# Fused recurrent attention and top-2 mixture of experts: the moving columns of the matmuls are read in another order

### Which function is being tuned?

```python
def attn(x):                       # x is (8, 1024, 256), layernormed by the caller
    h = rmsnorm(x, gamma)
    q, kv, a = split(h @ w_qkva.T, 3)
    a = sigmoid(a)
    y = scan(y_t = a_t * y_(t-1) + kv_t)      # along the 1024 positions
    return q * y

def ffn(x):                        # 8 groups of 1024 tokens, 8 experts, H = 1368
    logits = x @ router_w          # top-2 gating, capacity 256 per group and expert
    dispatch, combine = gating_top2(logits)
    xe = dispatch.T @ x            # per expert 8 * 256 = 2048 rows of 256
    hidden = gelu(xe @ w0[e]) * (xe @ w1[e])
    return combine @ (hidden @ wo[e])

x = x + attn(layernorm(x))
x = x + ffn(layernorm(x))
```

### What does the change do?

The tiles `xThi` and `xTlo` now hold each row of 512 columns as two halves of 256 with 32 unused columns behind each half, and begin 16 columns further on in memory. The instructions that write them write the two halves in one instruction. A projection or up matmul reads four columns (16 bytes) of the first half, four of the second, four of the first, and so on, and writes its PSUM columns in the same order, so that each result stands where it stood. For the first of the two halves of a group (projection) and the first two of the four tiles (up), the runs of four are taken from the last to the first. A down matmul reads the runs of four of its 256 columns in steps of four runs (run 0, 4, 8, ..., then 1, 5, ...), and writes in that order. The up matmuls of the last chunk work on 128 weight columns in place of 88; the 40 more rows of the result are not read by anything.

```diff
+def lines(ap):
+    return ap.rearrange("p (i q c) -> p q i c", q=4, c=4)
+
+def in_halves(ap):
+    return ap.rearrange("p (h t) -> p h t", h=2)
+
+def in_turn(ap, back):
+    runs = ap.rearrange("p h (i c) -> p i h c", c=4)
+    return runs[:, ::-1, :, :] if back else runs
...
+    HALF = T // 2 + 32
...
-        xThi = sb("xThi", [P, 2, KD, T], F32R)
-        xTlo = sb("xTlo", [P, 2, KD, T], F32R)
+        def halves_apart(name):
+            tile = sb(name, [P, 2 * KD * 2 * HALF + 32], F32R)[:, 16:16 + 2 * KD * 2 * HALF]
+            sb(name + "_tail", [P, 96])
+            return tile.rearrange("p (b k h t) -> p b k h t", b=2, k=KD, h=2)[:, :, :, :, 0:T // 2]
+        xThi = halves_apart("xThi")
+        xTlo = halves_apart("xTlo")
...
-                    act.activation(xThi[:, h, k, :], tA[k][:, :], ACT.Copy, scale=gamma[:, k:k + 1]).then_inc(split_hi, 1)
+                    act.activation(xThi[:, h, k, :, :], in_halves(tA[k][:, :]), ACT.Copy, scale=gamma[:, k:k + 1]).then_inc(split_hi, 1)
...
-                            last = pe.matmul(dst[:, :], (wThi, wTlo)[wp][:, k, cols], (xThi, xTlo)[xp][:, h, k, :],
+                            last = pe.matmul(in_turn(in_halves(dst[:, :]), h == 0), (wThi, wTlo)[wp][:, k, cols],
+                                             in_turn((xThi, xTlo)[xp][:, h, k, :, :], h == 0),
...
-                            last = pe.matmul(up[hc % 2][w][0:n, :], (whi, wlo)[wp][:, hc, at:at + n],
-                                             (xThi, xTlo)[xp][:, t % 2, k, :],
+                            last = pe.matmul(in_turn(in_halves(up[hc % 2][w][:, :]), t < 2), (whi, wlo)[wp][:, hc, at:at + P],
+                                             in_turn((xThi, xTlo)[xp][:, t % 2, k, :, :], t < 2),
...
-                        last = pe.matmul(yb[j // 2][:, (j % 2) * D:(j % 2 + 1) * D],
+                        last = pe.matmul(lines(yb[j // 2][:, (j % 2) * D:(j % 2 + 1) * D]),
                                          (hhi, hlo)[xp][0:n, hc % 3, j * P:(j + 1) * P],
-                                         (whi, wlo)[wp][0:n, hc, 2 * KD * P:WCOL],
+                                         lines((whi, wlo)[wp][0:n, hc, 2 * KD * P:WCOL]),
```

More of the change, by code:

```diff
@@ L667, in prepare @@
                     wait(act, ft, e, KD * FT, KD * t + k + 1)
-                    act.activation(xThi[:, t % 2, k, :], tA[k][:, :], ACT.Copy).then_inc(fx_hi, 1)
+                    act.activation(xThi[:, t % 2, k, :, :], in_halves(tA[k][:, :]), ACT.Copy).then_inc(fx_hi, 1)
             def step(i):
@@ L799, in split1 @@
                     wait(dve, split_hi, g, 4, 2 * h + k + 1)
-                    dve.scalar_tensor_tensor(out=xTlo[:, h, k, :], in0=tA[k][:, :], scalar=gamma[:, k:k + 1],
-                                             in1=xThi[:, h, k, :].bitcast(F32), op0=ALU.mult,
+                    dve.scalar_tensor_tensor(out=xTlo[:, h, k, :, :], in0=in_halves(tA[k][:, :]), scalar=gamma[:, k:k + 1],
+                                             in1=xThi[:, h, k, :, :].bitcast(F32), op0=ALU.mult,
                                              op1=ALU.subtract).then_inc(split_lo, 1)
@@ L941, in prepare @@
                     wait(dve, fx_hi, e, KD * FT, KD * t + k + 1)
-                    dve.tensor_tensor(xTlo[:, p, k, :], tA[k][:, :], xThi[:, p, k, :].bitcast(F32),
+                    dve.tensor_tensor(xTlo[:, p, k, :, :], in_halves(tA[k][:, :]), xThi[:, p, k, :, :].bitcast(F32),
                                       ALU.subtract).then_inc(fx_lo, 1)
@@ L1167, in up_chunk @@
             def up_chunk(e, t, hc):
-                n = P if hc < HC - 1 else HLAST
                 c = HC * t + hc
```

### What did one profiled run look like?

The page is one execution under the profiler, slowest core; times in us unless marked ns, Lnnn a source line. Parts: engine busy times, 40 slices in busy tenths (PEclk is TensorE's granted clock), DMA queues, the critical chain, the costliest instruction groups (busy, mean ns, idle before and its releaser), DMA issues.

```text
span 1847.6 us, 28176 instructions
## 1 busy us (share of the span) xinstructions
PE 1761.1 (95%) x10284; PEld 1532.6 (83%) x10284; DVE 832.2 (45%) x1672; ACT 720.3 (39%) x1242; POOL 395.2 (21%) x309
## 2 busy tenths in 40 slices
PE   5998987999999999999999999999999999999995
PEld 4777776888888888888888888888888888888884
DVE  4887864333533353335333443344334433353331
ACT  4655543333533353334333443344333433343331
POOL 3366656311111110111111111111111111111111
PEclk8989886999999999999999999999999999999998
DMA  9346423211511150115111411142113211232222
GB/s 307 124 165 225 176 102 118 59 23 19 111 19 23 22 115 18 24 24 115 24 24 24 109 30 24 24 95 44 24 24 83 56 24 24 63 76 59 80 57 57
DMA packets 113037, 129.76 MB, mean 70 GB/s; under 512 B 14552, under 2 KB 100504, under 8 KB 112792
## 3 DMA queue, kind: packets, MB, share of 16 engines
q1 hardware_dynamic: 88344, 94.21, 16.9%
q0 software_dynamic: 24576, 33.83, 10.8%
HBM read 68.23 MB, written 68.16 MB: 74 GB/s over the span
## 4 chain that ended last, share of the span: by engine, by line
PE 87%; DVE 4%; issue 2%; POOL 2%; ACT 2%; DMA 1%; SPq 0%; DVEq 0%; ACTq 0%; POOLq 0%
PE bank L1183 53%; PE bank L1199 27%; PE bank L1047 4%; PE bank L1122 2%; POOL slots L546 1%; PE bank L1092 1%; DVE y L808 1%; DVE st L829 0%; POOL pw L529 0%; PE bank L1082 0%; DVE wlo L997 0%; DMA router<-in_L_ffn_router_w 0%; POOL sums L597 0%; ACT x2nT L645 0%; DVE xTlo L800 0%
## 5 line engine op out<-in xcount | busy, mean ns | idle before, releaser
L1008 DVE TENSOR_TENSOR y<-bank,sig 128x512 f32<-128x512 f32 (+1 forms) x352 | 243.0, 690 | 625.8 <-PE bank L1183 624.8
L597 POOL DMA_INDIRECT sums<-xring x128 | 206.9, 1617 | 1291.2 <-ACT xring L749 1178.5
L1183 PE MATMUL bank<-xThi,whi 128*128 128x512 f32 (+1 forms) x1408 | 443.0, 396 | 12.3 <-DVE wlo L997 10.3
L1183 PE MATMUL bank<-xTlo,whi 128*128 128x512 f32 (+1 forms) x1408 | 438.8, 393 | 0.0
L1183 PE MATMUL bank<-xThi,wlo 128*128 128x512 f32 (+1 forms) x1408 | 437.9, 392 | 0.0
L735 ACT ACTIVATE hhi<-y 128x512 fp32r<-128x512 f32 (+1 forms) x352 | 222.4, 632 | 540.1 <-DVE y L1008 540.1
L1199 PE MATMUL bank<-whi,hhi 128*128 128x256 f32 (+1 forms) x1408 | 399.5, 284 | 0.0
L1199 PE MATMUL bank<-wlo,hhi 128*128 128x256 f32 (+1 forms) x1408 | 398.2, 283 | 0.0
L1199 PE MATMUL bank<-whi,hlo 128*128 128x256 f32 (+1 forms) x1408 | 398.1, 283 | 0.0
L1011 DVE TENSOR_TENSOR hlo<-y,hhi 128x512 fp32r<-128x512 f32 (+1 forms) x352 | 243.5, 692 | 246.1 <-ACT hhi L735 246.1
L729 ACT ACTIVATE sig<-bank 128x512 f32<-128x512 f32 (+1 forms) x352 | 210.3, 597 | 310.0 <-PE bank L1183 309.9
(11 more groups left out here) (109 smaller groups left out, 1086.8 us busy)
## 6 DMA issues: line engine op xcount, KB each, us to landing
stage<-in_L_ffn_w_kernel SPq DMA_DIRECT2D x160, 128.0 KB, 2.8
slots<-fill SPq DMA_DIRECT2D x32, 520.0 KB, 5.3
xring<-slots SPq DMA_DIRECT2D x32, 520.0 KB, 3.5
stage<-in_L_ffn_wo_kernel SPq DMA_DIRECT2D x80, 128.0 KB, 2.9
xring<-in_L_attn_x SPq DMA_DIRECT2D x16, 512.0 KB, 3.9
sums<-xring SPq DMA_DIRECT2D x16, 512.0 KB, 3.3
slots<-rows,sloti POOLq DMA_INDIRECT x128, 3.3
sums<-xring POOLq DMA_INDIRECT x128, 3.8
```

Source lines behind the costliest of these rows:

```text
L597: pool.indirect_dma_start(sums[:, :], bass.IndirectOffsetOnAxis(idx, 0), ysb[:, t % 2, j, :], None, compute_op=ALU.add).then_inc(added, 16)
L1008: dve.tensor_tensor(hf[0:n, hc % 2, :], up[hc % 2][1][0:n, :], gel[0:n, hc % 2, :], ALU.mult).then_inc(mul_done, 1)
L1183: last = pe.matmul(up[hc % 2][w][0:n, :], (whi, wlo)[wp][:, hc, at:at + n], (xThi, xTlo)[xp][:, t % 2, k, :], start=m == 0 and k == 0, sto ...
```

### What were the times without the change?

| | |
|---|---|
| median of 3 runs | 1848.4 us |
| the profiled execution's own time | 1849.55 us |
| its span in the profile | 1847.6 us |
| mean granted TensorE clock | 0.966 of full speed |
| TensorE matmul busy | 1761.1 us (95%), 10284 matmuls |
| TensorE weight load busy | 1532.6 us (83%) |
| VectorE busy | 832.2 us (45%) |
| ScalarE busy | 720.3 us (39%) |
| GpSimd busy | 395.2 us (21%) |

### What did the forecast say?

The prediction took TensorE to bound the kernel. It put 9024 matmuls times 12 ns, 108 us, as the most to win and expected about half, 53 us, giving 1796 us, with a range of 1738 to 1862 us.

### What happened to the run time?

Change in run time: +1.6%.

The changed kernel takes 1876.88 us (median of 8 runs, 1874.54 to 1880.99) against 1847.4 us before (median of 8 runs, the three given at the start among them): ratio 1.0161, 95% interval 1.015 to 1.0172. It is 29 us slower.

What follows compares the result with a forecast made beforehand.

Steps and rivals of the forecast that it cites:

- The sign: Whole kernel: faster by 53 us, to 1796 us; chances faster 0.5, within 0.2% 0.2, slower 0.3.
- What bounds the kernel: Where the change acts: TensorE, busy 99% between 600 and 1400 us, so any matmul gain or loss reaches the end.
- The writes in two halves: Instructions writing the two halves of xThi and xTlo: claimed to be off the path.
- The wider last chunk: Up matmuls of the last chunk: claimed to cost nothing, as a matmul's time goes by its moving columns.
- the fixed 12 ns of each matmul: Every matmul: about 12 ns independent of width, taken as collisions with the weight load's reads; about half expected avoided.
- All matmuls counted alike: 4224 up, 4224 down, 576 projection matmuls: 9024 times 12 ns, 108 us at most; about half expected, 53 us.
- The named way to the other side: Each 16-byte jump in memory or PSUM costs 0.42 ns: all 373 us, about 2222 us; slower overall had chance 0.3.

Runs made afterwards that it cites:

- run 241: Not a label: 241 is ns per up matmul at 1152 bytes, in the kernel before with another reading order in each tile; that run took 1891.78 us.

### Why was the prediction wrong?

**The sign.** The prediction forecast 1796 us, 53 us faster, within 1738 to 1862 us. The kernel takes 1876.88 us, 29 us slower. The main cause is the moving read of the up matmuls: four columns from one half and four from the other in turn, on the new layout, take 241 to 243 ns a matmul where the straight read took 229, and 4224 of them make 55 us. The down matmuls' new order gave 21 us back. With the up and projection order alone the kernel took 1900.24 us; with the same reads but PSUM written straight it took 1902.14 us; with straight reads and the changed PSUM order 1846.06 us; the kernel before took 1848.96 us beside them. So the loss is in the reads from SBUF.

**What bounds the kernel: right.** That a matmul's gain or loss would reach the end held. Between 600 and 1400 us TensorE is busy for 99% of the time in both kernels at a granted clock of 0.99 to 1.00, and the changes in the matmuls' distances, +55 us for the up and -21 us for the down ones, come out near the growth of the span, 31.3 us. The writes in two halves stayed off the path: ScalarE's takes 587 ns against 586, and VectorE's 682 ns in both. The wider last chunk cost nothing either: with straight reads its up matmuls took 228.9 ns with 128 weight columns, where they had taken 232.4 with 88.

**The step that failed: the fixed 12 ns of each matmul are collisions with the weight load, and another order of reading avoids half of them.** A fixed part is there, though the size depends on how it is read: one chunk gave 12 ns, the medians over the second stage (229.0 ns for 512 columns, 119.4 for 256) give 2 x 119.4 - 229.0 = 9.8 ns. It did not shrink with the weight load. Cutting the weights from 128 columns to 32, which brought the load's own record from 190 to 108 ns, left a matmul over the two halves one after the other at 233 ns, and on the old layout the chunk with 88 weight columns took 232.4 ns, more than the 229.0 of those with 128. (Straight reads beside loads of 32 columns were measured on the new layout alone.) What the narrow load did reach is the cost that the change added: the alternating read went from 243.5 to 239.9 ns. The forecast took a cost that no order had been shown to change and gave every order the same gain for it. In fact the orders differ in sign: steps of four runs took the down matmuls from 119.4 to 114.0 ns (1823.31 us with that order alone, 26 us faster), the alternation between two halves took the up ones the other way. What the fixed part is made of stays open.

**All matmuls counted alike: wrong, with that step.** The sum gave 6 ns to 9024 matmuls (54 us, written as 53). The down ones gained 3.3 to 6.2 ns; that this is near 6 is luck, as no run shows that they avoid collisions with the weight load. The up ones lost 11.7 to 14.4 ns. The 576 projection matmuls read in turn as well and went from a median of 229 ns to 242, which would make 7 us. The second stage began at 304 us as against 305 before; as that start ranges from 300 to 305 us over the traces, a few us of theirs can't be told.

**The named way to the other side: right in direction, wrong in size.** It charged every jump between 16-byte pieces 0.42 ns, in memory or PSUM, 54 ns for an up matmul and 373 us in all. The jumps in PSUM cost nothing (229 ns). In SBUF 128 jumps of the up matmul cost 12 to 14 ns in all, layout included, about a quarter of that price, and not for every order: 512 columns in steps of four runs took 225 ns, less than the straight 229, with as many jumps. By the Trainium skill, SBUF — State Buffer, Specifications (TRN2), a 16-byte line needs two or more hits for full bandwidth and each crossing to a new line pays a penalty. The runs here have four hits in each line in every order, and still the orders range from 225 to 251 ns, so here the order of the lines counts beside the hits within them.

**What the layout adds.** With the new layout and the two halves, 1152 bytes apart, read one after the other, an up matmul took 233.4 ns, 4.4 more than before; alternating added 10.1. By these, an estimate, 4224 x 4.4 ns = 19 us of the up matmuls' 55 us come with the layout, for which the forecast had no term, and the rest with the alternation. Without a gap, 1024 bytes apart on the old layout, the alternation took 251 ns, and at 1152 bytes in the same run 241: the gap of the change softens the loss that the alternation makes.

**What stays open.** Why one sequence of places is slower than another was not isolated. The time depends on the distance between the two places (251, 243 and 241 ns at 1024, 1056 and 1152 bytes), but three distances don't give a rule. These three also began elsewhere in memory than the change's tiles and read the same columns for both halves of the inner dimension; the change's forwards tiles, with the same 1152 bytes, took 243 ns and not 241. The forms that were measured in one tile each come from one run. And in steps of four runs both the reads and the PSUM writes went in that order, for down and for up matmuls; that the gain lies in the reads is likely, as another order of writing left the up matmuls at 229 ns, but not shown.

### What carries over to other kernels?

The order in which a matmul reads its moving columns moved this kernel, bound by TensorE, by 1.4% one way and 2.8% the other, even at whole 16-byte pieces: test each order by itself before orders are combined. Here one part gained 26 us and the other lost 51, and the sum hid the gain. Read the cost as the distance of starts in a stretch of equal matmuls, tile by tile: one kernel with another form in each tile then measures four orders in one run. A fixed cost that the profile shows isn't a cost that the change can reach, until something has been seen to move it.

### What did the runs show of the hardware that had not been expected?

- A down matmul of the same code took 113.2 ns in the tiles whose up matmuls read backwards, 116.1 and 115.3 ns in the two that read forwards, and 114.0 ns in all tiles beside straight up matmuls. The neighbours' order still shows at the twelfth down matmul after them (114 ns to the next start beside backwards ones, 119 ns in tile 2). The runs do not show how.
- Up matmuls with 88 weight columns took 232.4 ns in the kernel before, where those with 128 took 229.0; with the down order alone changed, they took 226.9 and 229.3 ns. Fewer weight columns were first slower and then faster, with nothing of their own changed.
- Backwards reading of two halves in turn was 2.7 ns a matmul faster than forwards in the changed kernel (240.7 against 243.4 ns), and 3.2 ns faster with the down order put back (240.3 against 243.5). It is the direction and not the tile: tile 0 read forwards took 243.5 ns too.
- The distance of starts is not even within a stretch. In the kernel before, the first five up matmuls after down ones are 228 to 236 ns apart and the other seven 226 to 227 ns; the first down one is 113 to 114 ns from the next and the later ones 119 to 120 ns. A change of one kind of matmul for the other costs or gives some ns of its own.
- With PSUM written in runs of four columns, alternately in two halves of a bank, an up matmul took 229 ns, as with straight writes.
